# Token stage and gate choice by halves of the batch, inside attention and the first experts

**Trace summary.** One profiled execution on the slowest core, in us unless ns is written; L12 is line 12 of the kernel. 1 busy time (PEld: TensorE's weight loads), 2 busy tenths in 40 slices (PEclk: granted clock), 3 DMA queues, 4 the chain that ended last, 5 costly groups with the idle time before them and its releaser, 6 DMA issues.

```text
span 1160.4 us, 20728 instructions
## 1 busy us (share of the span) xinstructions
PE 941.0 (81%) x4884; PEld 709.2 (61%) x4885; DVE 623.0 (54%) x2166; ACT 414.5 (36%) x1018; POOL 407.5 (35%) x458
## 2 busy tenths in 40 slices
PE   0819999789999986899999886199999999999600
PEld 0716888667777764677777665156666666666400
DVE  5453444413333344788886866235555555555456
ACT  2513323333222223466654633133333333333200
POOL 6700000000000002146665655536666666665500
PEclk9968999759999997999997966579999999999855
DMA  8250000000000008501111111412222222222297
GB/s 254 60 147 1 0 1 0 1 1 1 1 0 0 0 1 191 112 33 53 56 53 38 49 52 55 120 52 78 75 78 76 78 76 75 78 75 73 77 254 202
DMA packets 50798, 76.16 MB, mean 66 GB/s; under 512 B 10287, under 2 KB 41307, under 8 KB 50333
## 3 DMA queue, kind: packets, MB, share of 16 engines
q1 hardware_dynamic: 31872, 44.82, 15.2%
q0 software_dynamic: 13824, 27.21, 7.2%
q10 hardware_dynamic: 5056, 3.57, 1.2%
HBM read 43.43 MB, written 31.25 MB: 64 GB/s over the span
## 4 chain that ended last, share of the span: by engine, by line
PE 67%; DVE 12%; DMA 6%; issue 6%; ACT 4%; SPq 3%; POOL 2%; ACTq 0%; DVEq 0%; POOLq 0%
PE bank L1229 8%; PE wide L1004 7%; PE bank L1248 7%; PE wide L1229 7%; PE bank L1022 5%; PE wide L892 4%; DMA out<-inner 3%; PE bank L1238 3%; PE wide L1139 3%; PE bank L1220 2%; SPq L356 2%; PE bank L898 2%; PE bank L941 2%; PE bank L1013 2%; PE wide L1117 1%
## 5 line engine op out<-in xcount | busy, mean ns | idle before, releaser
L491 POOL DMA_INDIRECT ycomb<-inner,dest x128 | 128.8, 1007 | 60.1 <-issue 54.0
L471 POOL DMA_INDIRECT slots<-rows,slot_s x128 | 125.5, 981 | 68.9 <-issue 34.2
L435 POOL MEMSET rows<- 32x4656 f32 x1 | 4.0, 3973 | 377.0 <-DVE stats L1557 377.0
L796 ACT COPY inner<-bank 96x256 f32<-96x256 f32 x128 | 47.0, 367 | 180.0 <-PE bank L1220 180.0
L1248 PE MATMUL bank<-early,inner 97*128 (+1 forms) x512 | 108.1, 333 | 0.7 <-DVE inner L1864 0.7
L500 POOL TENSOR_TENSOR inner<-inner 128x192 f32<-128x192 f32 x128 | 74.3, 581 | 85.9 <-ACT inner L803 53.1
L1229 PE MATMUL bank<-early,inner 97*128 (+1 forms) x256 | 99.2, 510 | 5.8 <-issue 4.6
L1850 DVE COPY inner<-inner 128x1 f32<-128x1 f32 x128 | 19.7, 154 | 156.0 <-PE bank L1229 73.6
L1004 PE MATMUL wide<-rows,xT 97*113 (+1 forms) x256 | 95.8, 497 | 2.9 <-issue 2.8
L1229 PE MATMUL wide<-early,inner 97*128 (+1 forms) x256 | 96.4, 499 | 0.6 <-ACT inner L796 0.6
L1248 PEld LDWEIGHTS bank<-early,inner 97*128 97x128 f32 (+1 forms) x512 | 80.6, 191 | 5.6 <-issue 1.5
(11 more groups left out here) (283 smaller groups left out, 1975.9 us busy)
## 6 DMA issues: line engine op xcount, KB each, us to landing
inner<-slots SPq DMA_DIRECT2D x128, 97.0 KB
inner<-ycomb SPq DMA_DIRECT2D x16, 672.0 KB
early<-in_m SPq DMA_DIRECT2D x1, 4608.0 KB
rows<-in_x SPq DMA_DIRECT2D x4, 864.0 KB, 8.1
rows<-in_f SPq DMA_DIRECT2D x2, 1728.0 KB
out<-inner ACTq DMA_DIRECT2D x16, 168.0 KB
early<-in_m SPq DMA_DIRECT2D x1, 2304.0 KB
slots<-rows,slot_s POOLq DMA_INDIRECT x128, 2.4
```

Of the source, the lines that this page charges most:

```text
L471: G.indirect_dma_start(out=slots_d, out_offset=bass.IndirectOffsetOnAxis(ap=slot_s[:, t, k:k + 1], axis=0), in_=rowbuf[:, slot, k, :], in_ ...
L491: G.indirect_dma_start(out=ycomb_d, out_offset=bass.IndirectOffsetOnAxis(ap=dest[:, slot, :], axis=0), in_=ys[:, slot % 2, :], in_offset=N ...
L796: nc.scalar.copy(xTm[0:HC, slot % 2].rearrange("p h n -> p (h n)"), bank[0][0:HC, 0:256])\
```

**Starting point.**

- time, median of 3 runs: 1160.19 us (1158.31 to 1160.58)
- time of the profiled execution: 1162.4 us
- its span: 1160.4 us
- TensorE matmuls busy: 941.0 us, 81%
- VectorE / ScalarE / GpSimd busy: 623.0 / 414.5 / 407.5 us
- mean granted clock of TensorE: 0.885

**Computes.**

```python
xn = (x - mean) * rsqrt(var + EPS) * ln_w + ln_b            # per image, over all its pixels
xc = einsum('bchw,oc->bohw', xn, conv_w) + conv_b
h  = patches(xc) @ proj_w.T + proj_b + pos_emb               # (32, 36, 192)
h  = concat([h, one_hot(x_txt, 8000) @ table], axis=1)       # (32, 113, 192); an id out of range gives zeros
h  = h + linear_attention(layernorm(h))                      # 12 heads, relu(q), relu(k)
z  = layernorm(h)
s  = softmax(mean(z, axis=1) @ Wg.T)                         # per image, 3 experts
h  = h + max(s) * expert[argmax(s)](z)                       # gelu(z @ W1 + b1) @ W2 + b2
h  = h + ttt_attention(layernorm(h))
h  = h + 4 of 16 experts per token (dispatch, matmuls, combine)
```

**Change tried.** The images' statistics are made in two halves of 16. Five of the eleven patch groups are made ahead of attention; the other six are worked off inside it, one per pair from the fourth pair on, on all three engines. The layer norm statistics of the tokens come in four lots of images (8, 6, 10, 8), three of them inside attention. Blanking is gone: an out-of-range id now fetches a row of zeros added to the table. The gate's token mean is taken from `h` itself, with the reciprocal deviation as the moving column and the shift added by one matmul, for the first 16 images inside attention and for the others inside the first experts; the choice follows by halves too, and the preparation of the second layer's weights moves into the first experts. The statistics for the second layer are finished by halves. Zero rows and padding rows come by transfers in place of GpSimd's memsets. The loops over the pairs are unrolled fully.

```diff
+PATCHES = (B + GRP - 1) // GRP
+AHEAD = 5
...
+def patch_after(t):
+    return t + AHEAD - 3 if 3 <= t and t + AHEAD - 3 < PATCHES else None
...
+        patch_bank = [bank[2 + g % 2] if g < AHEAD else bank[2] for g in range(PATCHES)]
...
+                for j in range(pieces(g)):
+                    sp.dma_start(h[0:NI, g * GRP + j, :], tok[NI * j:NI * j + NI, g % SLOTS_R, :])\
+                      .then_inc(S[f"tok_piece{g % SLOTS_R}"], 16)
+            for g in range(PATCHES):
+                put(g)
+            sp.wait_ge(S["tok_xg"], PATCHES)
...
-            sp.wait_ge(S["filled"], 2)
+            sp.wait_ge(S["ffn_stat"], B)
+            sp.dma_start(rowbuf[96:128].rearrange("p s k w -> p (s k w)"), zero_d).then_inc(S["filled"], 16)
+            load_rows(m1, m1_d, S["load_moe"])
+            load_rows(m2, m2_d, S["load_moe"])
...
+            sp.dma_start(fill.rearrange("p j w -> p (j w)"), fill_d).then_inc(S["filled"], 16)
+            sp.wait_ge(S["filled"], 32)
...
-            sp.wait_ge(S["ffn_stat"], B)
-            load_rows(m1, m1_d, S["load_moe"])
-            load_rows(m2, m2_d, S["load_moe"])
...
                 gather(b)
             G = nc.gpsimd
-            pool.wait_ge(S["load_idx"], 48)
-            pool.wait_ge(S["ffn_stat"], B)
-            G.memset(rowbuf[96:128, :, :, :], 0.0).then_inc(S["filled"], 1)
-            pool.wait_ge(S["filled"], 1)
-            G.memset(fill[:, :, 0:C], 0.0)
-            G.memset(fill[:, :, C + 1:RW], 0.0)
...
+            def patch_normalise(g):
+                act.wait_ge(S["tok_rstd"], 1 + (g * GRP + pieces(g) - 1) // HALF)
+                for j in range(pieces(g)):
                     b = g * GRP + j
-                    v = X[:, bass.ds(b, 1), :].rearrange("p a w -> p (a w)")
...
-            with act.Fori(0, 10) as g:
-                patch_normalise(g, GRP)
-            patch_normalise(10, 2)
-            act.wait_ge(S["mask"], 3)
-            act.wait_ge(S["tok_piece0"], 16 * (5 * GRP + 2))
-            act.wait_ge(S["tok_piece1"], 16 * 5 * GRP)
-            act.wait_ge(S["gathered"], 16 * B)
-            with act.Fori(0, B // 4) as turn:
-                for j in (1, 3):
-                    b = turn * 4 + j
-                    v = h[:, bass.ds(b, 1), :].rearrange("p a c -> p (a c)")
-                    ins = nc.scalar.activation(v, v, ACT.Identity, scale=keep[:, 0, bass.ds(b, 1)])
-                ins.then_inc(S["masked_odd"], 1)
+            for g in range(AHEAD):
+                patch_normalise(g)
...
+            def gate0_exp(half):
+                act.wait_ge(S["gate0_step"], half + 1)
+                c = slice(half * HALF, (half + 1) * HALF)
+                nc.scalar.activation(gsm[:, 1, c].rearrange("p b e -> p (b e)"), gsm[:, 0, c].rearrange("p b e -> p (b e)"),
+                                     ACT.Exp).then_inc(S["gate0_exp"], 1)
+            att_normalise(0)
+            att_normalise(1)
+            att_xT(0)
+            for t in range(PAIRS):
+                att_values(t)
+                if t + 1 < PAIRS:
+                    att_xT(t + 1)
+                if t > 0:
+                    att_oT(t - 1)
+                if t + 2 < PAIRS:
+                    att_normalise(t + 2)
+                if patch_after(t + 2):
+                    patch_normalise(patch_after(t + 2))
+                if t == 12:
+                    gate0_exp(0)
+            att_oT(PAIRS - 1)
...
             def ttt_normalise(t):
+                act.wait_ge(S["ln_ready"], 7 + 2 * t // HALF)
...
+            def patches(g):
                 pe.wait_ge(S["tok_xg"], g + 1)
-                when(pe, S["tok_sum"], g - 1)
+                when(pe, S["tok_sum"], g - 1 if g < AHEAD else g)
                 for k in range(CHUNKS):
-                    ins = pe.matmul(bank[slot][0:NI * count, 0:C], xg[:, slot, k, 0:NI * count],
+                    ins = pe.matmul(patch_bank[g][0:NI * pieces(g), 0:C], xg[:, g % 2, k, 0:NI * pieces(g)],
                                     convT[:, k // 2, k % 2, :], start=(k == 0), stop=(k == CHUNKS - 1))
                 ins.then_inc(S["tok_mm"], 1)
...
             pe.wait_ge(S["load_att"], 112)
-            pe.wait_ge(S["tok_sum"], 11)
             def att_turn(t, slot):
+                if t == 12:
+                    pe.wait_ge(S["gate0_gm"], 1)
+                if t == 13:
+                    pe.wait_ge(S["gate0_step"], 1)
                 turn_rows(slot, S["att_xn"], t + 1, S["att_xTs"], t, S["att_xT"])
...
+                pe.wait_ge(S["tok_sum"], min(AHEAD + max(t - 2, 0), PATCHES))
...
+            def gate0_mean(half):
+                c = slice(half * HALF, (half + 1) * HALF)
+                pe.wait_ge(S["ln_ready"], 5 + half)
+                pe.matmul(bank[0][0:HC, 0:2 * HALF].rearrange("p (k b) -> p k b", k=2), ones[0:N, 0:HC],
+                          shift[:, c].rearrange("p (a b) -> p a b", a=1).broadcast_to([N, 2, HALF]), start=True, stop=False)
+                for j in range(HALF):
+                    b = half * HALF + j
+                    for k in range(2):
+                        ins = pe.matmul(bank[0][0:HC, HALF * k + j:HALF * k + j + 1], h[:, b, k * HC:k * HC + HC],
+                                        rstd[:, b:b + 1], start=False, stop=(j == HALF - 1 and k == 1))
+                ins.then_inc(S["gate0_mean"], 1)
+            def gate0_logit(half):
+                c = slice(half * HALF, (half + 1) * HALF)
+                pe.wait_ge(S["gate0_prod"], half + 1)
+                for k in range(2):
+                    ins = pe.matmul(bank[0][:, 0:HALF * E0], ones[0:HC, :], gprod[:, k, c].rearrange("p b e -> p (b e)"),
+                                    start=(k == 0), stop=(k == 1))
+                ins.then_inc(S["gate0_logit"], 1)
+            att_turn(0, 0)
+            for t in range(PAIRS):
+                slot = t % 2
+                if patch_after(t):
+                    pe.wait_ge(S["att_ksm"], t)
+                    patches(patch_after(t))
                 att_weights(t, slot)
-                first = isinstance(t, int) and t == 0
-                if not first:
+                if t == 1:
+                    patch_spread(1)
+                if t > 0:
                     att_fraction(t - 1, 1 - slot)
-                if not last(t, PAIRS):
+                if t + 1 < PAIRS:
                     att_turn(t + 1, 1 - slot)
-                if not (isinstance(t, int) and t < 2):
+                if t >= 2:
                     att_project(t - 2, slot)
                 att_product(t, slot)
-                if not first:
+                if t > 0:
                     att_turn_back(t - 1, 1 - slot)
-            att_turn(0, 0)
-            over_pairs(pe, attention)
+                if t == 0:
+                    patch_mean(1)
+                if t == 10:
+                    pe.wait_ge(S["att_xTs"], t + 2)
+                    gate0_mean(0)
+                if t == 11:
+                    pe.wait_ge(S["att_xTs"], t + 2)
+                    gate0_logit(0)
             att_fraction(PAIRS - 1, 1)
...
-            att_project(PAIRS - 1, 1)
-            pe.wait_ge(S["att_h"], PAIRS)
-            pe.wait_ge(S["att_qs"], PAIRS)
-            def gate0(t, slot):
-                pe.wait_ge(S["gate0_xn"], t + 1)
-                for i in range(2):
...
-            for k in range(2):
-                for m in range(2):
...
-            for k in range(2):
...
+            def inner_weights():
+                pe.wait_ge(S["load_ttt"], 240)
+                pe.wait_ge(S["tw_cent"], 1)
...
             ffn_turn(0, 0)
-            pe.wait_ge(S["tw_done"], 1)
-            over_pairs(pe, ffn)
+            att_project(PAIRS - 1, 1)
+            pe.wait_ge(S["load_ffn"], 80)
+            pe.wait_ge(S["gate0_ready"], 1)
+            pe.wait_ge(S["att_h"], PAIRS)
+            for t in range(PAIRS):
+                if t == B // 4:
+                    pe.wait_ge(S["gate0_ready"], 2)
+                ffn(t, t % 2)
+                if t == 0:
+                    pe.wait_ge(S["ffn_xTs"], t + 2)
+                    gate0_mean(1)
+                if t == 1:
+                    pe.wait_ge(S["ffn_xTs"], t + 2)
+                    gate0_logit(1)
+                if t == 4:
+                    pe.wait_ge(S["ffn_xTs"], t + 2)
+                    inner_weights()
             ffn_transpose(B - 1, 1)
             ffn_down(B - 1, 1, pe.value_load(sel[0:1, B - 1:B]))
...
-            dve.wait_ge(S["load_idx"], 48)
-            V.tensor_scalar(idxc[:, :], idx[:, :], 0, VOCAB - 1, ALU.max, ALU.min).then_inc(S["clipped"], 1)
-            V.tensor_scalar(keep[:, 0, :], idxm[:, :], 0, None, ALU.is_ge).then_inc(S["mask"], 1)
-            V.tensor_scalar(keep[:, 1, :], idxm[:, :], VOCAB - 1, None, ALU.is_le).then_inc(S["mask"], 1)
-            dve.wait_ge(S["mask"], 2)
-            V.tensor_tensor(keep[:, 0, :], keep[:, 0, :], keep[:, 1, :], ALU.mult).then_inc(S["mask"], 1)
...
```

(218 more changed lines are left out.)

334 lines of the change are left out of this document (156 added, 178 removed).

**Estimate beforehand.** Up to the second layer TensorE was taken as the engine the others serve, losing time at three stops. 81 us gained, 38 given back, some 4 gained: 1160 - 47 = 1113 us, between 1098 and 1134.

**Outcome.** The edit saved 3.1% of the run time.

The changed kernel took 1125.33 us, median of four runs (1119.12 to 1133.95), against 1160.38 us for the kernel before, timed beside it (median of four, 1158.31 to 1170.22): a ratio of 0.9687 with a 95% interval of 0.9592 to 0.9782, or 35 us less. The profiled execution took 1120.33 us, its span is 1118.5 us. Both kernels scatter by ten microseconds and more between executions; the last experiment shows where most of that comes from.

The account below looks back on a forecast made before the run.

Parts of the forecast that it names:

- 81 us gained at three places: Token stage, gate pass and handover, where all 32 images must be finished: 37 + 34 + 10 us gained.
- 38 us given back in line: Patch groups 7 us, pairs waiting for VectorE 14, mean columns 11, logits, weight preparation and their waits 6.
- some 4 us for the clock: At attention's start: some 4 us gained because TensorE does not come to attention after a long wait.
- 37, 34 and 10 us: Attention starts 37 us sooner, the gap before the experts shrinks by 34 us, the handover by 10 us.
- The six groups that move into attention: Patch groups inside attention: 2.21/2 = 1.1 us of TensorE each, 7 us together.
- the mean columns: Gate's token mean: 64 columns come back in line at 5.33/32 = 0.17 us each, 11 us.
- The waits of attention's pairs for VectorE: In attention: 14 us added for pairs waiting for VectorE, which has patch sums, lots of statistics and roots queued.
- The strongest way to the slower side: VectorE's chains hold nearly every attention pair 5 us more, 16 x 5 = 80 us, leaving some 1190 us; slower had 0.04.
- the padding transfers off the path: The transfers of padding rows were taken to be off the path; no time was given for them.

Follow-up runs that it names:

- the last experiment: Six more matmuls per pair of the second layer, into columns nobody reads, added to the changed kernel (1110.82 us) and to the kernel before (1144.70 us).

**Why the forecast held, and which of its terms did not.**

- The forecast was 1113 us, from 81 us gained at three places where all 32 images had to be finished, less 38 us given back in line, and some 4 us for the clock. Measured: 1125.33 us, in the stated range of 1098 to 1134, and faster as forecast. **The main cause is as it had it: three stops of TensorE are gone.** Attention's first transposes come at 47.12 us instead of 88.80, the gap before the experts is 1.80 us instead of 37.71, the handover to the second layer 0 instead of 11.17: 88.8 us. Attention (162.2 instead of 128.1 us) and the experts (193.6 instead of 177.2) give back 50.6. The second layer starts 38.2 us earlier, where the forecast's terms without the 4 us had 43.
- The gains were 37, 34 and 10 us in the forecast and 41.7, 35.9 and 11.2 measured. That the sum came as near as it did is partly luck: larger gains and shorter waits than forecast hid most of what the rest of the work in line cost beyond its price.
- **What failed is the price of the work in line.** "The six groups that move into attention cost TensorE 2.21/2 = 1.1 us each" took the twelve records of the row for two groups. They are one group: six matmuls with two records each. The groups take 2.2 us each, 13.2 in all where 7 were forecast. With 0.36 us of idle time ahead of each they hold a pair for 10.2 us instead of 7.66, 15.3 us in all.
- The same slip halved the mean columns: 32 records in 5.33 us are 16 columns, 0.33 us each. The forecast had 11 us for 64; they took 7.98 us in attention and 6.84 in the experts, and with the columns left out the two stages were 18.1 us shorter. Some 4 us of this is the low clock behind them (eight records in 5.04 us instead of 2.58, four in 2.74 instead of 1.29).
- The waits of attention's pairs for VectorE were oversized: 14 us forecast, 6.2 us of idle TensorE measured, 2.2 of them ahead of the groups. The strongest way to the slower side, that nearly every pair of attention would be held 5 us, did not come: from the second pair on, only three steps waited for more than 0.4 us, for 1.9, 1.6 and 0.9 us.
- Two terms were put at nothing, or came to nothing. Finishing half of the second layer's statistics inside the experts has no price in the forecast; with all of them after the last expert the experts were 5.0 us shorter. And the 4 us for a TensorE that does not come to attention after a long wait, a term without a row, did not appear: from attention's first transposes to the second pair's queries the granted clock was 0.75 before and 0.74 after.
- Net, by undoing one part at a time: with the whole token stage ahead of attention, attention's last pair came 6.3 us later; against the kernel before, the token part is worth 39.8 us of earlier start less 22.0 us in line, 17.8 us. The gate is worth 35.9 - 21.4 = 14.5 us: 5.7 for its place inside, and 8.8 because even with all of it between the stages the gap was 28.9 us. In these 8.8 us are an earlier first mean column (5.5 us), shorter means (1.9 us) and the weight preparation that left the gap (2.8 us), less 1.4 us for logits and choice by halves; no run parts the form of the mean from the rest. The handover is worth 11.2 - 5.0 = 6.2 us: with the statistics in one piece it was 5.3 us long, so 5.8 are the memsets and 0.3 the halves. The sum, 38.5 us, is the earlier start of 38.2.
- The handover's gain came for a reason that the forecast did not see. It called the padding transfers off the path; but GpSimd's memsets, which they replace, had stretched two VectorE instructions of the handover to 3.60 and 2.85 us; with the statistics in one piece and no memset beside them they took 0.18 and 0.19 us. The Trainium skill's GPSIMD Engine Reference (section Key points) states that GpSimd shares its SBUF interfaces with VectorE, with contention for VectorE instructions in a mode that uses both ports or with two SBUF inputs; the trace shows such contention for these two instructions of one input, while three neighbours with two inputs that ran beside a memset kept 0.2 us (a fourth, issued behind the first stretched one, ended with it); in which mode an instruction ran no run here shows.
- The remainder between 38 us at the second layer's start and 35 us in the median lies within the scatter of the second layer, whose instructions are nearly the same: 717.5 us before, 713.8 us after, 722.9 us with the gate between the stages. Much of it is pairs of about 22 us, in which TensorE's clock is at 0.50 for most of the time: two, three and four in these traces. Their number does not give the order by itself, as what follows the last pair differs too (459.0 us before, 454.3 after). With six small matmuls more per pair none was left, the second layer took 700.0 and 701.4 us, and the two kernels took 1144.70 and 1110.82 us, 33.9 us apart.

**What to carry to other kernels.**

Price moved work from a whole unit of it: divide a stage's records by the units that the code issues, before a row's count is taken for a number of units. When a stop is dissolved into its neighbours, most of its work comes back there: of 35.9 us at the gate 14.5 were kept. And when variants differ in a stage whose instructions are the same, compare the times at that stage's start before the whole times; here a variant that costs 5 us at that start looked like 14 in the profiled executions and 9 in the medians.

**What the runs showed of the hardware that was not expected.**

- TensorE's clock fell within a run of one-column matmuls without a break: 64 records in 7.98 us had a mean granted clock of 0.65 although the engine was busy for all of it, and the next 5 us had 0.54; with both halves of the columns between the stages, where the clock had already fallen, 64 records took 10.21 us and the stretch had 0.50. The Trainium skill's page TensorE: Matmul & The Clock Gate (Part 1) says that the throttled state is the default and that "activity releases the throttle"; in this trace the clock fell to the lower level, 1.2 GHz, on an engine that its records show busy all the time.
- In the second layer the low clock can lock to the order of the pairs: in both kernels, once it has begun, every third pair takes 21.8 to 21.9 us, with 14.08 and 15.35 us between, until the last pairs. It need not: with the statistics in one piece a single pair took 21.79 us and the rhythm did not go on. Six matmuls of 96 columns per pair end this and make the layer 12 us shorter in the changed kernel and 17 us in the kernel before, though they add work.
